# Two-layer graph attention: keys written across halves, a quarter of the comparisons on GpSimd, and the last edge count in the last stage

## What was changed

Keys: the buffer for two heads and the transfers are gone. ScalarE and VectorE write the parts of a head's keys straight to where the attention reads them, each in two instructions of 64 partitions, and one of the two crosses from one half of the partitions to the other. Mask: GpSimd compares every fourth piece, ahead of its work on the values; the comparison is with "equal" and not "not equal", with another constant. Edge words: the last group is turned at the start of the third stage. Counts: the first of the late counts stands behind the last projection of the third stage, and the last one at the start of layer 1's attention, with a bank of its own. The first stage ends without a drain of GpSimd.

```diff
-EDGE_BITS = -32.0
-MINUS_CLIP_WORD = 0xB0B0B0B0 - (1 << 32)
+NO_EDGE_BITS = -32.0
+CLIP_WORD = 0x50505050
...
-        block = ctx.enter_context(nc.Block())
+        block = ctx.enter_context(nc.Block(no_gpsimd_drain=True))
...
-        def parts(st, m):
-
-            to = k_split[m] if m < PAIRS else l0.q_parts[:, st, m - PAIRS]
-            return to[:, 0, :], to[:, 1, :]
+        def bias(packed, rows, h):
+            return packed[rows, FC * F + h:FC * F + h + 1]
+
+        def half(side):
+            return slice(side * DH, (side + 1) * DH)
+
+        def keys(st, h):
+
+            at = l0.k_parts[:, h, st * STEP:(st + 1) * STEP]
+            return at[half(0)], at[half(1)]
...
+        def by_pool(n):
+            return n % MASK_PIECES == 0
+
+        def zero_found(n):
+
+            pooled = n // MASK_PIECES + 1
+            return (zero_by_pool, pooled) if by_pool(n) else (zero_ready, n + 1 - pooled)
...
-                    sp.wait_ge(nonzero_ready, n - A_RING + 1)
+                    sp.wait_ge(*zero_found(n - A_RING))
                     sp.wait_ge(signed, n - A_RING + 1)
...
-            def place(st, m):
-
-                cols = slice(st * STEP, (st + 1) * STEP)
-                pool.wait_ge(low_ready, MATS * st + m + 1)
-                for side in range(2):
-                    source = k_split[m][side * DH:(side + 1) * DH]
-                    for part in range(2):
-                        pool.dma_start(l0.k_parts[part * DH:(part + 1) * DH, 2 * m + side, cols], source[:, part, :]
-                                       ).then_inc(parts_placed[m], DMA)
+            def find_zero(n):
+
+                g, r = pieces[n]
+                pool.wait_ge(adj_loaded[n % A_RING], DMA * (n // A_RING + 1))
+                nc.gpsimd.tensor_scalar(l0.clip_mask[:, r * PIECE:(r + 1) * PIECE, g * QG:(g + 1) * QG],
+                                        adj_in[n % A_RING][:], 0.0, NO_EDGE_BITS, ALU.is_equal, ALU.mult
+                                        ).then_inc(zero_by_pool, 1)
...
-            for st in range(STEPS):
-                if st == 1:
+            for n in range(NT // 2):
+                find_zero(MASK_PIECES * n)
+                if n % 2:
+                    keep_whole(n)
+                split_values(n)
+                if n == 1:
                     split_bo()
-                for m in range(PAIRS):
-                    place(st, m)
-                for n in range(TT // 2 * st, TT // 2 * (st + 1)):
-                    if n % 2:
-                        keep_whole(n)
-                    split_values(n)
...
+            def take_high(st, m):
+
+                slot = MATS * st + m
+                bank = qk_ps[slot % QK_BANKS]
+                if m >= PAIRS:
+                    h = m - PAIRS
+                    nc.scalar.activation(l0.q_parts[:, st, h, 0], bank[:], ACT.Identity, bias=bias(wq_in, slice(0, P), h)
+                                         ).then_inc(high_ready, 1)
+                    return
+                for side in range(2):
+                    h, rows = 2 * m + side, half(side)
+                    last = nc.scalar.activation(keys(st, h)[0], bank[rows], ACT.Identity, bias=bias(wk_in, rows, h))
+                last.then_inc(high_ready, 1)
...
-                    if st >= 1 and m < PAIRS:
-                        act.wait_ge(parts_placed[m], st * 4 * DMA)
+                    take_high(st, m)
                     slot = MATS * st + m
-                    nc.scalar.activation(parts(st, m)[0], qk_ps[slot % QK_BANKS][:], ACT.Identity, bias=bias(m)
-                                         ).then_inc(high_ready, 1)
                     for n in range(first_piece[slot], first_piece[slot + 1]):
                         sign_edges(n)
...
-                                        adj_in[n % A_RING][:], 0.0, EDGE_BITS, ALU.not_equal, ALU.mult
-                                        ).then_inc(nonzero_ready, 1)
+                                        adj_in[n % A_RING][:], 0.0, NO_EDGE_BITS, ALU.is_equal, ALU.mult
+                                        ).then_inc(zero_ready, 1)
...
-                dve.wait_ge(nonzero_ready, n + 1)
-                nc.vector.tensor_scalar(words, words, MINUS_CLIP_WORD, None, ALU.bitwise_xor).then_inc(mask_ready, 1)
+                dve.wait_ge(*zero_found(n))
+                dve.wait_ge(*zero_found(n + 1 - MASK_PIECES))
+                nc.vector.tensor_scalar(words, words, CLIP_WORD, None, ALU.bitwise_xor).then_inc(mask_ready, 1)
 
             def take_low(st, m):
 
                 slot = MATS * st + m
                 dve.wait_ge(high_ready, slot + 1)
-                high, low = parts(st, m)
-                nc.vector.scalar_tensor_tensor(out=low, in0=qk_ps[slot % QK_BANKS][:], scalar=bias(m), in1=high,
-                                               op0=ALU.add, op1=ALU.subtract).then_inc(low_ready, 1)
+                bank = qk_ps[slot % QK_BANKS]
+                if m >= PAIRS:
+                    h = m - PAIRS
+                    high, low = l0.q_parts[:, st, h, 0], l0.q_parts[:, st, h, 1]
+                    nc.vector.scalar_tensor_tensor(out=low, in0=bank[:], scalar=bias(wq_in, slice(0, P), h), in1=high,
+                                                   op0=ALU.add, op1=ALU.subtract).then_inc(low_ready, 1)
+                    return
+                for side in range(2):
+                    h = 2 * m + side
+                    high, low = keys(st, h)
+                    last = nc.vector.scalar_tensor_tensor(out=low, in0=bank[half(side)], scalar=bias(wk_in, half(0), h),
+                                                          in1=high, op0=ALU.add, op1=ALU.subtract)
+                last.then_inc(low_ready, 1)
...
-                        find_nonzero(n)
+                        if not by_pool(n):
+                            find_zero(n)
                         if n % MASK_PIECES == MASK_PIECES - 1:
                             turn_to_clip(n)
-                            if n >= MASK_PIECES:
+                            if MASK_PIECES <= n < len(pieces) - MASK_PIECES:
                                 turn_to_edges(n - MASK_PIECES)
...
-            turn_to_edges(len(pieces) - 1)
-            dve.wait_ge(edges_ready, len(pieces) // MASK_PIECES)
+            dve.wait_ge(edges_ready, len(pieces) // MASK_PIECES - 2)
+            dve.wait_ge(signed, len(pieces))
             dve.wait_ge(mask_ready, len(pieces) // MASK_PIECES)
             dve.wait_ge(v_split, NT // 2)
...
-        degree = [v1_ps[0][:], spread_ps[0]]
+        degree = v1_ps[0]
...
@@ -896,17 +923,13 @@
             for k in range(CHUNKS - 1):
                 turn(k + 1)
                 project(k)
-                if k == CHUNKS - 1 - PER_QUARTER:
-
-                    count_edges(0)
+            project(CHUNKS - 1)
+            count_edges()
             for n in range(QUARTERS):
                 chunks = range(PER_QUARTER * n, PER_QUARTER * (n + 1))
-                if n == 1:
-                    count_edges(1)
                 for k in chunks:
                     turn_back(k)
                 if n == 0:
-                    project(CHUNKS - 1)
                     pe.wait_ge(no_edge_ready, 1)
                 if n >= 1:
                     spread_source(n - 1)
...
             for k in range(CHUNKS):
                 copy_context(k)
-                if k == CHUNKS - PER_QUARTER:
-                    find_edgeless(0)
+            find_edgeless()
             for n in range(QUARTERS):
                 chunks = range(PER_QUARTER * n, PER_QUARTER * (n + 1))
 
                 second_norm(n)
-                if n == 1:
-                    find_edgeless(1)
...
+            def turn_last_edges():
+
+                for rows in (slice(0, NT // 2), slice(NT // 2, NT)):
+                    words = c.edge_bytes[:, rows, N - QG:].bitcast(I32)
+                    nc.vector.tensor_scalar(words, words, EDGE_WORD, None, ALU.bitwise_and).then_inc(last_edges_ready, 1)
...
+            turn_last_edges()
             extend_w1()
...
-        acc = [ps(f"acc{k}", [P, BANK_T, 2, DV], F32) for k in range(PSUM_BANKS)]
+        acc_bank = [ps(f"acc{k}", [P, 512], F32) for k in range(PSUM_BANKS)]
+        acc = [bank[:, 0:BANK_T * 2 * DV].rearrange("p (t s d) -> p t s d", t=BANK_T, s=2) for bank in acc_bank]
+
+        degree = acc_bank[PSUM_BANKS - 2]
+        assert len(banks[0]) <= PSUM_BANKS - 2
...
         def _(pe):
             nc.tensor.transpose(turned_rows(), l1.src[:].rearrange("p h t -> p (h t)"), c.ident[:]).then_inc(rows_ready, 1)
+            for j in range(NT):
+                mm = nc.tensor.matmul(degree[:], c.ones16[:], c.edge_bytes[:, j, late_group(1, N)].bitcast(F8),
+                                      start=j == 0, stop=j == NT - 1)
+            mm.then_inc(degree_ready, 1)
             pe.wait_ge(rows_copied, 1)
...
                 if q == UNITS - 1:
                     pe.wait_ge(totals_ready, h + 1)
+                    if n == 0:
```

(69 more changed lines are left out.)

## What the kernel has to compute

```python
q, k, v = x @ Wq.T + bq, x @ Wk.T + bk, x @ Wv.T + bv          # 4 heads of 64
s = clip(q @ k.T / 8, -10, 10); s = where(adj == 0, -10, s)
ctx = sum over chunks of softmax(s[chunk]) @ v[chunk]
h = layernorm(x + layernorm(ctx @ Wo.T + bo + x) * gamma + beta)
p = h @ W                                                      # 4 heads of 64
e = leaky_relu(p @ a_src + (p @ a_dst).T, 0.2); e = where(adj > 0, e, -9e15)
out = layernorm(h + elu(softmax(e) @ p))
```

## Where the time went without the edit

| what | before |
| --- | --- |
| median time of the slowest core | 520.48 us |
| lowest time | 520.15 us |
| profiled execution: its own time | 520.16 us |
| profiled execution: span of its slowest core | 518.4 us |
| first stage | 0 to 80.5 us |
| layer 0's attention | 80.5 to 306 us |
| between the attentions | 306 to 362 us |
| layer 1's attention | 362 to 518.4 us |
| VectorE's last operation of the first stage: two turns of edge words | 78.93 us, 1.29 us long |

### One profiled run, no edit

One profiled execution on the slowest core, in us unless ns is written; L12 is line 12 of the kernel. 1 busy time (PEld: TensorE's weight loads), 2 busy tenths in 40 slices (PEclk: granted clock), 3 DMA queues, 4 the chain that ended last, 5 costly groups with the idle time before them and its releaser, 6 DMA issues. The chain is left out here.

```text
span 518.4 us, 18824 instructions; the slowest of 8 cores (510.2 to 518.4 us)
## 1 busy us (share of the span) xinstructions
PE 472.9 (91%) x8145; PEld 370.8 (72%) x8145; DVE 446.8 (86%) x829; ACT 425.2 (82%) x792; POOL 282.8 (55%) x240
## 2 busy tenths in 40 slices
PE   4998997999999999999999979897788999999990
PEld 1554542777777777777777768666788999999990
DVE  0668997999999999999999957983999899999995
ACT  2575994999999999999999962474999999967935
POOL 1559664999999999999999944740000000000011
PEclk9998997999999999999999989999789899999996
DMA  6999970000000000001700000000202002000004
GB/s 164 313 326 321 338 241 1 1 3 4 1 3 2 3 3 1 3 3 32 201 2 3 3 2 1 0 3 0 86 4 83 4 4 87 4 4 5 4 4 162
DMA packets 13635, 31.46 MB, mean 61 GB/s; under 512 B 2480, under 2 KB 7792, under 8 KB 13168
## 3 DMA queue, kind: packets, MB, share of 16 engines
q1 hardware_dynamic: 12528, 28.15, 17.2%
q0 software_dynamic: 1024, 2.10, 1.3%
HBM read 26.02 MB, written 2.13 MB: 54 GB/s over the span
## 5 line engine op out<-in xcount | busy, mean ns | idle before, releaser
L694 POOL TENSOR_TENSOR attend_rest<-attend_probs 128x1024 f16<-128x1024 f32 (+1 forms) x128 | 210.9, 1680 | 12.6 <-ACT attend_probs L618 12.5
L643 DVE SCALAR_TENSOR_TENSOR attend_probs<-attend_s_ps,layer_clip_mask 128x1024 f32<-128x1024 f32 x128 | 156.5, 1224 | 13.8 <-PE attend_s_ps L577 13.8
L618 ACT ACTIVATE attend_probs<-attend_probs 128x1024 f32<-128x1024 f32 x128 | 144.1, 1126 | 10.9 <-DVE attend_probs L643 10.8
L577 PE MATMUL attend_s_ps<-staging_memory,layer_k_parts 128*128 128x512 f16 x512 | 133.3, 385 | 4.5 <-PEq L163 3.8
L627 ACT ACTIVATE attend_o_ps<-attend_o_ps,attend_inverse 128x64 f32<-128x64 f32 x448 | 106.2, 351 | 0.2 <-DVE attend_inverse L650 0.2
L602 PE MATMUL attend_o_ps<-layer_v_split,attend_probs 128*128 128x64 f16 x896 | 95.4, 195 | 0.0
L601 PE MATMUL attend_o_ps<-layer_v_split,attend_probs 128*128 128x65 f16 x896 | 95.1, 192 | 0.0
L604 PE MATMUL attend_o_ps<-layer_v_split,attend_rest 128*128 128x65 f16 x896 | 94.8, 191 | 0.0
L601 PEld LDWEIGHTS attend_o_ps<-layer_v_split,attend_probs 128*128 128x128 bf16 x896 | 87.3, 101 | 7.2
L602 PEld LDWEIGHTS attend_o_ps<-layer_v_split,attend_probs 128*128 128x128 bf16 x896 | 83.2, 97 | 7.2
L604 PEld LDWEIGHTS attend_o_ps<-layer_v_split,attend_rest 128*128 128x128 f16 x896 | 83.5, 99 | 0.0
(11 more groups left out here) (139 smaller groups left out, 869.7 us busy)
## 6 DMA issues: line engine op xcount, KB each, us to landing
project_adj_in<-adjT SPq DMA_DIRECT2D x32, 512.0 KB, 8.0
project_xT_in<-xT SPq DMA_DIRECT2D x4, 512.0 KB, 8.0
layer_k_parts<-project_k_split POOLq DMA_DIRECT2D x32, 64.0 KB, 6.0
staging_memory<-in_x SPq DMA_DIRECT2D x4, 512.0 KB, 9.7
attend_src_row<-src_rows SPq DMA_DIRECT2D x2, 1024.0 KB, 4.9
out<-staging_memory SPq DMA_DIRECT2D x4, 512.0 KB, 3.0
layer_src_row<-src_rows SPq DMA_DIRECT2D x1, 1024.0 KB, 7.0
project_wq_in<-in_Wq SPq DMA_DIRECT2D x1, 258.0 KB, 12.3
```

What stands on the lines that cost most here:

```text
L577: mm = nc.tensor.matmul(s_ps[u % S_RING][:, kt, :], l0.k_parts[:, h, keys], l0.q_parts[:, g, h, part], start=part == 0, stop=part == 1)
L618: nc.scalar.activation(probs[u % P_RING][:], probs[u % P_RING][:], ACT.Exp, bias=EXP_BIAS, scale=SCALE).then_inc(probs_ready, 1)
L643: nc.vector.scalar_tensor_tensor(out=probs[u % P_RING][:], in0=s_ps[u % S_RING][:], scalar=-RAW_CLIP, in1=l0.clip_mask[:, KT * j:KT * (j + ...
L694: nc.gpsimd.tensor_tensor(rest[u % P_RING][:, :, start:], words[:, :, start:], halves[:, :, 2 * start + 1::2], ALU.subtract).then_inc(rest ...
```

## On the chip

The edit cost 3.5% of the run time.

Over four executions of each kernel the medians are 543.67 us after the change and 520.32 us before it. Two executions after it and one before it ran in a slower state, with a lower granted clock on the cores of a die, so every time from here on is a median of the other executions. The kernel took 538.2 us after the change and 520.15 us before it in the same comparison: a ratio of 1.0348, with a 95% interval of 1.0323 to 1.0372. It is 3.5% slower. The profiled execution's slowest core has a span of 536.3 us, where it was 518.4 us.

The account below looks back on a forecast made before the run. Bounds: VectorE in the first stage's second half, a TensorE-ScalarE chain ending the stage between the attentions, and layer 1's first attention units. 520.5 - 1.5 + 1.4 + 0.5 gave about 520.9; predicted 520.5 us, range 516.5 to 524.0.

Parts of the forecast that it names:

- The first stage was to become about 1.5 us shorter: First stage: GpSimd's comparisons, keys across halves, later edge words and about 2.5 us of meetings net about 1.5 us less.
- the sum: Whole kernel: 520.5 - 1.5 + 1.4 + 0.5, about 520.9 us.
- meetings with VectorE: First stage: a comparison meeting a GpSimd operation took 1.12 us, not 0.68; eight more cost some 2.5 us, an estimate.
- The way to slower that the prediction named: First stage: GpSimd's comparisons behind value splits stall transfers; about 531 us at 2.7 per four steps; slower by over 2%: 0.04.
- The keys went as forecast: First stage: half-partition instructions last as long as whole ones, VectorE 6.0 us more; waits of 4.7 and 2.5 us go.
- The forecast's own terms without GpSimd: First stage, VectorE: keys take 6.0 us back; a wait of 2.5 us and edge words of 1.3 us go.
- Between the attentions +1.4 us was forecast: Between the attentions: first count delays first turn back, 330.55 to about 337 us; second count's 3.6 us gone; end 1.4 later.
- Layer 1's attention was to lose at most 0.5 us: Start of layer 1's attention: the count runs while TensorE waits for its first matrices, costing at most 0.5 us.

## Review

### Why the prediction was wrong

The prediction was 520.5 us in a range of 516.5 to 524.0; the kernel took 538.2 us, where it took 520.15 before. The main cause is the comparison of every fourth piece of the adjacency matrix on GpSimd, in its place behind the split of the values: with all comparisons put back on VectorE, and everything else of the change kept, the kernel took 522.2 us, and the first stage 77.8 us on the cores' mean and not 94.2. That is 16.3 us; the whole loss against the kernel before is 18.0 us of the mean span.

- **The first stage was to become about 1.5 us shorter; it became 14.7 us longer.** The step that failed is the price of GpSimd's comparisons. They entered the sum only as 2.5 us for meetings with VectorE, and they cost 16.3 us. Their own duration was never priced, and it is 3.63 to 4.08 us on the profiled core, where VectorE needed 0.77. Nor does the sum hold anything for the buffer of the ring that stays taken until GpSimd is through.
- **The loop.** Transfers go out in order, so one buffer that isn't released stops all later pieces. A late piece lets ScalarE copy the values, the copy lets GpSimd split them, and behind the split stands the comparison that releases an older buffer. The transfers waited 51.5 us for GpSimd's comparisons. The first split of each of the four steps came 23.1, 22.1 and 17.4 us after that of the step before; these were 16.0, 14.2 and 13.2 us before the change. With the comparison moved ahead of the split, at an unchanged 3.9 us, the kernel took 522.2 us. With a comparison of 64 columns, 0.9 us, in the old place, it took 526.42 us. Either remedy takes away most of the loss. A short comparison ahead of the split was not run.
- **The way to slower that the prediction named was this one.** It said that the comparisons stand behind the value splits, come late for the ring of six and stall the transfers, for 531 us at 2.7 us in each of four steps, and it left the slower side a chance of 0.04. The mechanism was right, and both its size and its chance were too small: 16.3 us over four steps are 4.1 us each.
- **The keys went as forecast.** Two instructions of 64 partitions last as long as two of 128 would (749 ns against 746 on VectorE, 684 against 684 on ScalarE), and the 4.7 us wait for the transfers is gone. With VectorE keeping all comparisons the stage was 1.6 us shorter than before the change, so the relief of VectorE was not needed for that; this kernel also had the later edge words and no drain, which were not taken apart. It took 522.2 us, and the kernel with the counts alone moved 524.96, so the keys, the edge words and the missing drain gave back some 2.8 us together. The forecast's own terms without GpSimd make that stage 2.2 us longer (6.0 for the keys less 2.5 for the wait and 1.3 for the edge words), so adding up VectorE's instructions did not give the stage's end.
- **Meetings on VectorE came near the forecast in sum, not one by one.** A meeting was to cost 0.44 us (1.12 against 0.68), which is 3.5 us for eight and not the 2.5 of the sum. VectorE's 24 comparisons took 892 ns on the mean, against 768 before: 3.0 us in all. A comparison that began 0.12 us behind one of GpSimd's (52.43 us) took 1.47 us; one that began in the midst of another (60.15 us) took 0.69, as long as one alone. The Trainium skill, GPSIMD Engine Reference, section 8 (Key points), says that GpSimd shares its SBUF interfaces with VectorE, and that VectorE instructions in a two-port mode or with two inputs in SBUF contend for them. The 1.47 us fits that, and the 0.69 us shows that not each overlap costs VectorE time; which mode the instruction ran in is not shown by the trace.
- **Between the attentions +1.4 us was forecast; it was +4.1.** The mechanism was right: the first count of edges had filled a wait of TensorE and now stands ahead of the first norm and turn back. With the counts alone moved, that stretch grew by 4.3 us and the kernel took 524.96 us, which lies above the range by itself. The term was mis-sized. The emptied wait of 3.00 us was followed by a granted clock of 0.64 from 343.3 to 348.1 us, where a group of four projections took up to 1.91 us and not 1.03. The delay began larger than forecast and shrank a little less: the first turn back was to come some 6.5 us later (330.55 to 337) and came 7.9 us later, counted from the stretch's first transpose; the next one came 3.9 us later and the stretch's end 3.2, with 1.4 forecast. These are core 0 after the change and core 1 before it.
- **Layer 1's attention was to lose at most 0.5 us; no loss or gain is clear.** On the mean it came out 0.5 us shorter in the change and 0.4 us longer with the counts alone moved, with the same code in this stage. The last count stands where TensorE waited 3.50 us for its first matrices, and takes 4.98 us; the products of the first positive matrix then took 2.0 us (387.3 to 389.3), against 3.5 before (365.9 to 369.4). From the stage's opening transpose to the end of these products it is 7.0 us after the change and 7.2 before. The first of these rows is TensorE's timeline before the change, the other two are it after:

```profile
365.92 0.21 PE L1264 MATMUL attend_acc<-attend_high,attend_positive 128*128 128x65 bf16 x1 [3.50 <-DVE attend_positive L1411]
...
382.47 4.98 PE L1274 MATMUL attend_acc<-const_edge_bytes,const_ones 128*128 128x512 fp8e4 x16
387.28 0.19 PE L1304 MATMUL attend_acc<-attend_high,attend_positive 128*128 128x65 bf16 x1
```

### What to carry to other kernels

Work that releases a ring's buffer belongs ahead of everything in its engine's order that waits for a later piece of the same ring; else each round of the ring contains that engine's work too. Here that move alone, with the comparison as long as it was, brought the kernel from 538.2 to 522.2 us. Before work moves to another engine, its duration there has to come from an operation of the same kind and types on that engine. Work that stands in a wait costs little there; here moving it left the wait empty and lengthened the path behind it.

### What the runs showed of the hardware

- GpSimd's comparison with a product, 1024 columns of int32 to int8, took 3.63 to 4.08 us on the profiled core, while its subtraction of 1024 columns of float32 takes 1.89 us in this kernel, a mean of 64. With 64 columns it took 0.89 us on the mean, by the profile's lengths. So a column takes some 2.9 ns, an estimate from (3.63 - 0.89) / 960; going by when GpSimd's next instruction began (3.58 and 0.37 us later) it is 3.3 ns. The Trainium skill, GPSIMD Engine Reference, section 3.1 (Elementwise), gives 1.8 cycles an element at 1.2 GHz as the best case, by which 1024 columns would take 1.54 us, an estimate. This operation took 2.4 times that at the least, and the measurement decides.
- Instructions that read one half of the partitions and write the other took no longer than those that stay in theirs: the 16 key instructions of ScalarE, of both kinds, took 682 to 686 ns, and VectorE's 16 took 743 to 754 ns.
- After 3.00 us without work, TensorE's granted clock fell in the next stretch. The columns are the window, its length, the busy time of TensorE, its weight loads, VectorE, ScalarE and GpSimd, then TensorE's granted clock, the DMA engines' busy share and GB/s; these are the stretch of the wait and the one behind it, after the change.

```profile
340.40:343.30 2.90, 0.00 (x0) 0.00 (x0) 2.83 (x12) 0.59 (x1) 2.33 (x2) 1.00 0.00 0
343.30:348.10 4.80, 4.73 (x16) 3.56 (x17) 4.73 (x17) 0.00 (x0) 3.02 (x7) 0.64 0.00 0
```

Of the two levels, 1.2 and 2.4 GHz, 0.64 is a mixture: part of that stretch ran at the lower one.
